# An audio tower on one core: the third pipeline step reordered, one odd blur tap moved to VectorE, and expert products paired in the middle steps

## The chip, the cores and the metric

One core of one Trainium2 chip runs the whole kernel. The metric is the device time of one execution in microseconds (us). A time of the profiled execution has its own span, from the first to the last instruction, and the device time around it.

## What is computed

For 32 sequences (`BATCH`) of 256 frames with 64 channels, in float32:

```
x = max_pool(x, window 2, stride 1); x = blur(x, taps 1/4 1/2 1/4); h = max_pool(x, window 2, stride 2)   # 128 frames
h = h + softmax(causal(Q K^T / 8)) V            # Q, K, V from layernorm(h)
xn = layernorm(h) * gamma + beta
logits = xn @ Wr + br; the two best of 8 experts get the softmax of their two logits as weights w
h = h + sum over e of w[e] * (gelu(xn @ W1[e] + b1[e]) @ W2[e] + b2[e])      # all 8 experts are computed
```

## The kernel before

The batch is cut into 8 tiles of 4 sequences, so that one tile is 512 columns (4 sequences by 128 frames). The input comes in 5 groups, the last three of 8 sequences each: group 4 serves tiles 6 and 7, and its pooled result `h_all` is needed for the first time by `moments_1(6)`. Each engine runs a program that is written out by hand, in order; an engine that waits on a semaphore holds everything behind it. There is no scheduler: the order of the calls is the order on the engine.

A tile passes through five stages, and the pipeline step k works on five tiles at once: `p = k` (first normalisation, scores), `t = k-1` (softmax and attention, second normalisation), `r = k-2` (routing logits, expert weights, first expert product), `d = k-3` (second expert product, weighting) and `o = k-4` (transposed back, added, stored). Steps up to k = 3 are written out one by one; steps 4 to 7 ("middle steps") are the function `step(k)` of each engine; then comes a written-out end.

What the names mean, by engine:

- **TensorE (PE).** `blur_even(g)`, `blur_odd_first(g)`, `blur_odd_rest(g)` (L886 to L912) are the blur as products with band matrices; the odd frames take two products into one bank. `up(r, e)` (L924) is x times W1 of expert e, as a high and a low part (L932, L933), into one of two banks `hidden[e % 2]`. So `up(r, e)` waits until `gelu(r, e-2)` has emptied its bank. `down(d, q)` (L935) is the second product of the expert pair q, two matmuls (four records in the trace), into `expert[q % 2]`; it waits until `combine` has emptied the bank two pairs back. `turn_x1`, `turn_probs`, `turn_x2`, `turn_w` and `close` are transposes; all but `turn_x1` and the late `close` share the one bank `turned`, and so wait for each other's readers. `turn_x2(t)` also waits for `take_w(t-1)` (L958), `close(o)` for the sum `y_sum` of GpSimd (L1044). `turn_w(r)` transposes the routing weights `w_sb`.
- **ScalarE (ACT).** `exps(t)`, `take_x1`, `take_probs`, `take_x2`, `take_u`, eight `gelu(r, e)` (L482), and `share_gap(r)`, a tanh of the gap between the two best logits, which waits for `rank(r)`. Exp and Gelu are in different tables: two table loads a step.
- **VectorE (DVE).** `pool_pairs` (first max), `take_even` and `pool_z` (middle blur tap of the even frames, second max), `moments_1`/`variance_1`, `smallest` (masked row minimum for the softmax), `residual`, `moments_2`, `scale_2`, `rank`/`choose`/`weigh` (the two best experts and their weights `w_sb`), `take_w` (weights out of `turned`, then SyncE sends them to HBM and back, spread over all partitions, as `w_bc`), `combine(d, q)` (L718, `yw = (expert + b2) * w_bc`), `take_v`, `finish`.
- **GpSimd (POOL).** `scale_1(n)` (L344, L338, L351: centred, 1/sqrt, scaled), `turn_spread_2(t)` (L358) and, behind a wait for `split2_ready`, the sum over the four pairs: `add_first`, `add_third` (L376, L381) and `add_last` (L388), which gives `y_sum`.
- **SyncE (SP).** `store(r-2)` stands ahead of `spread(r)` in its queue.

The order of step 3 on GpSimd and VectorE, on which much rests below:

```
POOL: scale_1(4), turn_spread_2(2), [wait split2 of tile 2], add_first(0), add_third(0), | add_last(0), scale_1(5) ...
DVE:  rank(1), take_even(4), pool_z(4), choose(1), moments_1(4), variance_1(4), take_v(3), residual(2), weigh(1),
      moments_2(2), combine(0,0), combine(0,1), take_w(1), scale_2(2), combine(0,2), combine(0,3), smallest(3)
```

Of the kernel before, what the change touches and what calls it, by code (L numbers as in the profile page):

```python
# [5 lines left out]
ALU = mybir.AluOpType  # L6
# [7 lines left out]
P = 128  # L14


def audio_tower(nc, x, band, rows, attn, w1, w1_cols, w2, out, w_dram):
    FRAMES, BATCH, C = x.shape
    T = FRAMES // 2
# [3 lines left out]
    TILES = BATCH // J  # L23
# [17 lines left out]
    with ExitStack() as ctx:  # L41
        ctx.enter_context(nc.allow_non_contiguous_dma(reason="biases of a few KiB, loaded once"))

        def sb(name, shape, dt=F32):
            return ctx.enter_context(nc.sbuf_tensor(name, shape, dt))

        def sem(name):
            return ctx.enter_context(nc.semaphore(name))
# [46 lines left out]

        x_sb = sb("x_sb", [P, 3, BATCH, C])
        y_all = sb("y_all", [P, 2, BATCH, C])
        z_even = [sb(f"z_even{i}", [P, 512]) for i in range(2)]
        h_all = sb("h_all", [P, BATCH, C])
        h2_all = sb("h2_all", [P, BATCH, C])  # L100
# [74 lines left out]
        y_ready = sem("y_ready")  # L175
        z_done = sem("z_done")
        z_even_ready = sem("z_even_ready")
        h_ready = sem("h_ready")
        stats1_ready = sem("stats1_ready")
        mom1_ready = sem("mom1_ready")  # L180
# [142 lines left out]
        def _(pool):  # L323
# [78 lines left out]
            scale_1(2)  # L402
            turn_spread_2(1)
            scale_1(3)
            for k in range(3, TILES):
                step(k)
            add_last(LAST - 3)
            turn_spread_2(LAST)
# [11 lines left out]
        def _(act):  # L420
# [67 lines left out]
            def step(k):  # L488
                p, t, r = k, k - 1, k - 2
                take_x2(r)  # L490
                exps(t)
                take_x1(p)
                take_probs(t)
                gelu(r, 0)
                gelu(r, 1)
                share_gap(r)
                take_u(p)
                for e in range(2, 6):
                    gelu(r, e)
                gelu(r, 6)  # L500
                gelu(r, 7)
# [37 lines left out]
            gelu(1, 1)  # L539
            share_gap(1)  # L540
            take_u(3)
            for e in range(2, E):
                gelu(1, e)
            for k in range(4, TILES):
# [25 lines left out]
        def _(dve):  # L570
# [15 lines left out]
            def take_even(g):  # L586
# [3 lines left out]
                                       scalar=taps_sb[:, 1:2], in1=BLUR_BANKS[g][0][:], op0=ALU.mult,  # L590
                                       op1=ALU.add).then_inc(z_even_ready, 1)

            def pool_z(g):
                lo, hi = GROUPS[g]
                width = (hi - lo) * C
                dve.wait_ge(z_done, 2 * g + 2)
                dve.wait_ge(z_even_ready, g + 1)
                V.tensor_tensor(h_all[:, lo:hi].rearrange("p b c -> p (b c)"), BLUR_BANKS[g][1][:, 0:width],
                                z_even[g % 2][:, 0:width], ALU.max).then_inc(h_ready, 1)
# [13 lines left out]
            def variance_1(n):  # L613
# [1 line left out]
                if n >= 1:  # L615
                    dve.wait_ge(rstd1_ready, n)
                V.tensor_scalar(ve1[:], mom1[:, :, 1], EPS, None, ALU.add).then_inc(ve1_ready, 1)  # L617

            def take_v(p):
                dve.wait_ge(v_done, p + 1)  # L620
                if p >= 2:
                    dve.wait_ge(attn_done, p - 1)
                V.tensor_copy(v_sb[p % 2][:, :, 0:C].rearrange("p (s i) c -> p i s c", s=2),
                              scores[:, 1, 2 * T:4 * T].rearrange("p (i s c) -> p i s c", i=2, s=2)).then_inc(v_ready, 1)

            def smallest(p):
                dve.wait_ge(scores_done, p + 1)
# [106 lines left out]
            def step(k):  # L734
                p, t, r, d, o = k, k - 1, k - 2, k - 3, k - 4
                if live(p + 1):
                    moments_1(p + 1)
                rank(r)
                if live(p + 1):
                    variance_1(p + 1)  # L740
                choose(r)
                combine(d, 0)
                take_v(p)
                if live(o):
                    finish(o)
                residual(t)
                weigh(r)
                moments_2(t)
                combine(d, 1)
                take_w(r)  # L750
                scale_2(t)
                combine(d, 2)
                combine(d, 3)
                smallest(p)
# [68 lines left out]
            scale_2(1)  # L823
            moments_1(3)
            variance_1(3)
            rank(0)
            choose(0)
            weigh(0)
            pool_pairs(4)
            take_w(0)  # L830
            smallest(2)
            rank(1)
            take_even(4)
            pool_z(4)
            choose(1)
            moments_1(4)
            variance_1(4)
            take_v(3)
            residual(2)
            weigh(1)  # L840
            moments_2(2)
            combine(0, 0)
            combine(0, 1)
            take_w(1)
            scale_2(2)
            combine(0, 2)
            combine(0, 3)
            smallest(3)
# [30 lines left out]
        def _(pe):  # L879
# [20 lines left out]
            def blur_odd_first(g):  # L900
                lo, hi = GROUPS[g]
                width = (hi - lo) * C
                if g >= 2:
                    pe.wait_ge(h_ready, g)
                MM(BLUR_BANKS[g][1][:, 0:width], blur[:, 2], y_all[:, 0, lo:hi].rearrange("p b c -> p (b c)"), start=True, stop=False,
                   skip_group_check=True)

            def blur_odd_rest(g):
                lo, hi = GROUPS[g]
# [25 lines left out]
            def down(d, q):  # L935
                pe.wait_ge(g_ready, E * d + 2 * q + 2)
                if d == 0 and q == 0:
                    pe.wait_ge(h_ready, 5)
                    pe.wait_ge(w2_in, 16)
                if d == LAST and q >= 2:  # L940
                    pe.wait_ge(least_ready, J * TILES)
                    pe.wait_ge(v_ready, TILES)
                elif PAIRS * d + q >= 2:
                    pe.wait_ge(yw_ready, PAIRS * d + q - 1)
                for half in range(2):
                    last = MM(pair_bank(d, q)[half * C:(half + 1) * C], w2_sb[:, 2 * q + half], g_sb[d % 2][2 * q + half][:],  # L946
                              start=True, stop=True)
                last.then_inc(expert_done, 1)
# [126 lines left out]
            def step(k):  # L1075
                p, t, r, d, o = k, k - 1, k - 2, k - 3, k - 4
                down(d, 0)
                down(d, 1)
                logits(r)
                up(r, 0)  # L1080
                turn_x1(p)
                up(r, 1)
                turn_probs(t)
                project(p)
                if live(o):
                    close(o)
                attend(t)
                down(d, 2)
                up(r, 2)
                up(r, 3)  # L1090
                score(p)
                turn_w(r)
                up(r, 4)
                up(r, 5)
                down(d, 3)
                up(r, 6)
                up(r, 7)
                turn_x2(t)
# [52 lines left out]
            score(2)  # L1151
            logits(1)
            up(1, 0)
            turn_w(0)
            up(1, 1)
            blur_even(4)
            blur_odd_first(4)
            turn_x1(3)
            turn_probs(2)
            blur_odd_rest(4)  # L1160
            project(3)
            attend(2)
            down(0, 0)
# [1 line left out]
            up(1, 2)  # L1165
            up(1, 3)
            score(3)
            turn_w(1)
            up(1, 4)
            up(1, 5)  # L1170
            down(0, 2)
            down(0, 3)
            up(1, 6)
            up(1, 7)
            turn_x2(2)
            for k in range(4, TILES):
# [78 lines left out]
```

## Time and profile before

| | us |
|---|---|
| median of 3 runs (lowest, highest) | 137.88 (137.63, 137.93) |
| device time of the profiled execution | 137.85 |
| its span, first to last instruction | 136.1 |
| busy: TensorE / VectorE / ScalarE / GpSimd | 128.6 / 105.9 / 87.4 / 57.4 |
| granted TensorE clock, whole span | 1.000 of full speed |
| length of a middle step, `turn_x2` to `turn_x2` (77.52 to 90.35) | 12.83 |

The busy times count how long instructions stood in an engine. The matmuls overlap each other in the trace: what one costs is the distance of the starts. Times of rows are us from the first instruction.

### The profile page before, as it was taken

Reading aid. Unit: us, or ns where it says so; the run is one execution under the profiler, and the core shown is the slowest. Engines: PE = TensorE matmul, PEld = TensorE weight load, DVE = VectorE, ACT = ScalarE, POOL = GpSimd, SP = SyncE. Lnnn points to the kernel's source line nnn. Section 1 sums busy time; section 2 is a strip of 40 time slices with the busy share of each in tenths; the row PEclk is TensorE's granted clock in tenths of the full one; section 3 lists DMA queues with packets and bytes.
Section 4 is the critical chain, followed back from the end, with each engine's and each line's share of the span. In section 5 each row is a group of like instructions: output and inputs, shape, how many; then the busy total and the mean of one; then the engine's idle time right before and its main releaser. Section 6 shows DMA issues by size and latency. Waiting matters only on the chain.

```text
span 136.1 us, 2552 instructions
## 1 busy us (share of the span) xinstructions
PE 128.6 (95%) x664; PEld 76.2 (56%) x664; DVE 105.9 (78%) x532; ACT 87.4 (64%) x160; POOL 57.4 (42%) x64
## 2 busy tenths in 40 slices
PE   6997999799989999999999999999999799979992
PEld 2384665566737444865595558546754655343462
DVE  3269888999995997698899979895987778674571
ACT  4012473678769548985998699779977894815300
POOL 3002752062600639704971584265028306442770
PEclk9999999999999999999999999999999999999999
DMA  3999600000007501920761092139004900956702
GB/s 66 329 222 393 254 5 0 5 0 0 0 5 200 113 9 29 242 77 5 175 143 39 18 244 51 41 86 223 9 7 120 211 21 7 216 136 163 184 5 77
DMA packets 9166, 14.05 MB, mean 103 GB/s; under 512 B 960, under 2 KB 3520, under 8 KB 9152
## 3 DMA queue, kind: packets, MB, share of 16 engines
q1 hardware_dynamic: 8432, 13.12, 36.3%
q10 hardware_dynamic: 720, 0.77, 2.6%
q8 instruction: 6, 0.10, 0.3%
q14 instruction: 8, 0.07, 0.2%
HBM read 12.70 MB, written 1.18 MB: 102 GB/s over the span
## 4 chain that ended last, share of the span: by engine, by line
PE 74%; DVE 14%; issue 5%; POOL 4%; ACT 1%; DVEq 0%; POOLq 0%
PE expert L946 21%; PE hidden L932 12%; PE hidden L933 9%; PE mixed L1013 4%; PE turned L884 4%; PE mixed L1027 2%; PE turned L999 2%; PE scores L987 2%; PE turned L960 2%; PE scores L975 2%; PE scores L977 2%; POOL rstd L338 1%; PE turned L1052 1%; PE expert L895 1%; PE scores L946 1%
## 5 line engine op out<-in xcount | busy, mean ns | idle before, releaser
L482 ACT ACTIVATE g_sb<-hidden,b_f 128x512 f32<-128x512 f32 x64 | 40.6, 684 | 18.2 <-PE hidden L933 18.1
L946 PE MATMUL expert<-g_sb,w_b 128*64 128x512 f32 x120 | 30.4, 610 | 0.5 <-DVE yw L718 0.5
L932 PE MATMUL hidden<-x2t,w_hi 128*128 128x512 f32 x64 | 29.0, 454 | 0.3 <-ACT g_sb L482 0.2
L933 PE MATMUL hidden<-x2t,w_lo 128*128 128x512 f32 x64 | 25.2, 394 | 0.0
L718 DVE SCALAR_TENSOR_TENSOR yw<-expert,w_b,w_bc 128x512 f32<-128x512 f32 x30 | 21.9, 747 | 4.0 <-PE expert L946 3.2
L932 PEld LDWEIGHTS hidden<-x2t,w_hi 128*128 128x128 f32 x64 | 12.1, 189 | 14.6 <-issue 13.4
L358 POOL TENSOR_TENSOR rstd<-ve,minus_half 128x4 f32<-128x4 f32 x8 | 8.1, 1009 | 28.7 <-DVE ve L657 28.7
L376 POOL TENSOR_TENSOR y<-yw 128x512 f32<-128x512 f32 x8 | 10.3, 1291 | 10.2 <-DVE split L668 8.3
L338 POOL TENSOR_TENSOR rstd<-ve,minus_half 128x4 f32<-128x4 f32 x8 | 9.1, 1136 | 9.8 <-DVE ve L617 9.8
L933 PEld LDWEIGHTS hidden<-x2t,w_lo 128*128 128x128 f32 x64 | 12.1, 190 | 0.8
L946 PEld LDWEIGHTS expert<-g_sb,w_b 128*64 128x64 f32 x120 | 6.8, 135 | 10.2 <-issue 7.0
L381 POOL TENSOR_TENSOR y<-y,yw 128x512 f32<-128x512 f32 x8 | 10.2, 1277 | 3.6 <-DVE yw L718 2.7
L344 POOL TENSOR_TENSOR centred<-h_all,mom 128x256 f32<-128x256 f32 x7 | 4.3, 616 | 17.4 <-DVE mom L610 17.4
L442 ACT ACTIVATE probs<-masked,least 128x128 f32<-128x128 f32 x32 | 10.2, 391 | 1.8 <-DVE least L633 1.7
L388 POOL TENSOR_TENSOR y_sum<-y,yw 128x512 f32<-128x512 f32 x7 | 8.9, 1272 | 3.7 <-DVE yw L718 2.9
L442 ACT ACT_TABLE_LOAD x6 | 7.7, 1283 | 1.9 <-DVE least L633 1.8
L1013 PE MATMUL mixed<-v_sb,probs_t 128*128 128x65 f32 x64 | 8.2, 271 | 0.7 <-ACT probs_t L460 0.7
L1013 PEld LDWEIGHTS mixed<-v_sb,probs_t 128*128 128x128 f32 x64 | 7.8, 192 | 1.5 <-ACT probs_t L460 1.5
L584 DVE TENSOR_TENSOR y_all<-x_sb 128x1024 f32<-128x1024 f32 (+1 forms) x5 | 5.5, 1096 | 3.9 <-DMA x_sb<-in_x 3.9
L482 ACT ACT_TABLE_LOAD x6 | 7.7, 1283 | 0.1
L633 DVE CUSTOM_DVE_ANT_0 masked<-scores,mask 128x128 f32<-128x128 f32 x32 | 7.3, 284 | 0.4 <-PE scores L987 0.3
L1027 PEld LDWEIGHTS mixed<-wr_hl,x2t 128*128 128x128 f32 x32 | 4.2, 190 | 5.3 <-issue 4.5
(145 smaller groups left out, 226.5 us busy)
## 6 DMA issues: line engine op xcount, KB each, us to landing
w_bc<-w_dram SPq DMA_DIRECT2D x30, 256.0 KB, 4.6
x_sb<-in_x SPq DMA_DIRECT2D x3, 768.0 KB, 7.6
out<-h_all SPq DMA_DIRECT2D x7, 128.0 KB, 1.9
x_sb<-in_x SPq DMA_DIRECT2D x2, 384.0 KB, 5.0
w_bc<-w_dram ACTq DMA_DIRECT2D x2, 256.0 KB, 5.5
w_cols_sb<-in_w_cols SPq DMA_DIRECT2D x1, 260.0 KB, 9.9
w_b<-in_w SPq DMA_DIRECT2D x1, 258.0 KB, 9.5
w_sb<-in_w SPq DMA_DIRECT2D x1, 256.0 KB, 6.1
```

The source lines that it names most:

```text
L338: nc.gpsimd.tensor_tensor(rstd1[n % 2][:], ve1[:], minus_half[:], ALU.pow).then_inc(rstd1_ready, 1)
L358: nc.gpsimd.tensor_tensor(rstd2[:], ve2[:], minus_half[:], ALU.pow).then_inc(rstd2_ready, 1)
L376: nc.gpsimd.tensor_tensor(y01[:], yw[0][:], yw[1][:], ALU.add).then_inc(sum_step, 1)
L381: nc.gpsimd.tensor_tensor(y012[:], y01[:], yw[2][:], ALU.add).then_inc(sum_step, 1)
L388: nc.gpsimd.tensor_tensor(y_sum[:], y012[:], yw[3][:], ALU.add).then_inc(sum_step, 1)
L442: nc.scalar.activation(probs[:, j], masked[:, j], ACT.Exp, bias=least[t % 2][:, j:j + 1], scale=-1.0).then_inc(probs_ready, 1)
L482: nc.scalar.activation(g_sb[r % 2][e][:], hidden[e % 2][:], ACT.Gelu, bias=b1_f[:, e:e + 1]).then_inc(g_ready, 1)
L718: V.scalar_tensor_tensor(out=yw[q][:], in0=pair_bank(d, q), scalar=b2_sb[:, q:q + 1], in1=w_bc[d % 2][:, q], op0=ALU.add, op1=ALU.mult).th ...
L932: MM(hidden[e % 2][:], w1_hi[:, e], x2t[r % 2][:], start=True, stop=False)
L933: MM(hidden[e % 2][:], w1_lo[:, e], x2t[r % 2][:], start=False, stop=True).then_inc(hidden_done, 1)
L946: last = MM(pair_bank(d, q)[half * C:(half + 1) * C], w2_sb[:, 2 * q + half], g_sb[d % 2][2 * q + half][:], start=True, stop=True)
L1013: last = MM(mixed[:, j * T:j * T + C + 1], probs_t[:, j], v_sb[t % 2][:, j], start=True, stop=True)
```

## The change

1. The last odd tap. For group 4, `blur_odd_rest(4)`, one 128 x 512 float32 product, goes away on TensorE. In its place VectorE computes `z_odd = tap * y_all[:, 1] + bank` and then takes the max of `z_odd` and `z_even`, both in SBUF (`pool_z_last`), where `pool_z(4)` took the max of PSUM and SBUF.
2. `take_v` for tiles 3 to 7 goes from VectorE to ScalarE (behind `take_u(3)` in step 3, behind `take_probs` in the middle steps).
3. Step 3 and what leads to it is reordered on VectorE, TensorE and GpSimd (below).
4. In the middle steps TensorE runs `down(d, 3)` right behind `down(d, 2)` rather than behind `up(r, 5)`; VectorE runs `combine(d, 1)` right behind `combine(d, 0)`, then `residual` and `moments_2`, and only then `finish` and `weigh`.

The core of the diff:

```diff
 # GpSimd
             scale_1(3)
-            for k in range(3, TILES):
+            turn_spread_2(2)
+            scale_1(4)
+            pool.wait_ge(split2_ready, 3)
+            add_first(0)
+            add_third(0)
+            for k in range(4, TILES):
                 step(k)
 # ScalarE, step(k); take_v(3) likewise behind take_u(3)
                 take_probs(t)
+                take_v(p)
                 gelu(r, 0)
 # VectorE
+            def pool_z_last():
+                g = len(GROUPS) - 1
+                lo, hi = GROUPS[g]
+                dve.wait_ge(z_done, 2 * g + 2)
+                V.scalar_tensor_tensor(out=z_odd[:], in0=y_all[:, 1, lo:hi].rearrange("p b c -> p (b c)"),
+                                       scalar=taps_sb[:, 1:2], in1=BLUR_BANKS[g][1][:], op0=ALU.mult,
+                                       op1=ALU.add).then_inc(z_odd_ready, 1)
+                dve.wait_ge(z_odd_ready, 1)
+                dve.wait_ge(z_even_ready, g + 1)
+                V.tensor_tensor(h_all[:, lo:hi].rearrange("p b c -> p (b c)"), z_odd[:], z_even[g % 2][:],
+                                ALU.max).then_inc(h_ready, 1)
...
                 combine(d, 0)
-                take_v(p)
+                combine(d, 1)
+                residual(t)
+                moments_2(t)
                 if live(o):
                     finish(o)
-                residual(t)
                 weigh(r)
-                moments_2(t)
-                combine(d, 1)
                 take_w(r)
...
             variance_1(3)
+            pool_pairs(4)
             rank(0)
+            smallest(2)
             choose(0)
             weigh(0)
-            pool_pairs(4)
             take_w(0)
-            smallest(2)
             rank(1)
             take_even(4)
-            pool_z(4)
-            choose(1)
-            moments_1(4)
-            variance_1(4)
-            take_v(3)
+            pool_z_last()
             residual(2)
-            weigh(1)
             moments_2(2)
             combine(0, 0)
             combine(0, 1)
+            scale_2(2)
+            choose(1)
+            weigh(1)
             take_w(1)
-            scale_2(2)
+            moments_1(4)
+            variance_1(4)
             combine(0, 2)
             combine(0, 3)
             smallest(3)
 # TensorE, step(k)
                 down(d, 2)
+                down(d, 3)
                 up(r, 2)
...
-                down(d, 3)
                 up(r, 6)
...
             up(1, 0)
+            blur_even(4)
+            turn_x1(3)
+            up(1, 1)
             turn_w(0)
-            up(1, 1)
-            blur_even(4)
+            turn_probs(2)
             blur_odd_first(4)
-            turn_x1(3)
-            turn_probs(2)
-            blur_odd_rest(4)
             project(3)
             attend(2)
             down(0, 0)
@@
             score(3)
-            turn_w(1)
             up(1, 4)
             up(1, 5)
             down(0, 2)
             down(0, 3)
             up(1, 6)
+            turn_w(1)
             up(1, 7)
             turn_x2(2)
```

With it `down(0, 0)` waits for `z_even_ready` 5 and `z_odd_ready` 1 in place of `h_ready` 5, and `blur_odd_first(4)` counts in `z_done`.

**TensorE, end of step 3.** `w_sb` is turned by `turn_w(1)`; `g_sb0_*` are the operands of `down(0, ..)`, `g_sb1_*` of `down(1, ..)`. Before, `turn_w(1)` has already run ahead of these rows:

```order
L946 MATMUL expert1<-g_sb0_6,w2_b2 64x512
L946 MATMUL expert1<-g_sb0_7,w2_b2 64x512
L932 MATMUL hidden0<-x2t1,w1_hi 128x512
L933 MATMUL hidden0<-x2t1,w1_lo 128x512
L932 MATMUL hidden1<-x2t1,w1_hi 128x512
L933 MATMUL hidden1<-x2t1,w1_lo 128x512
L960 MATMUL turned<-ident,split2 128x128 x4
```

and with the change:

```order
L963 MATMUL expert1<-g_sb0_6,w2_b2 64x512
L963 MATMUL expert1<-g_sb0_7,w2_b2 64x512
L948 MATMUL hidden0<-x2t1,w1_hi 128x512
L949 MATMUL hidden0<-x2t1,w1_lo 128x512
L1058 MATMUL turned<-ident,w_sb 32x128
L948 MATMUL hidden1<-x2t1,w1_hi 128x512
L949 MATMUL hidden1<-x2t1,w1_lo 128x512
L977 MATMUL turned<-ident,split2 128x128 x4
```

`turn_w(1)` moved from ahead of `up(1, 4)` to between `up(1, 6)` and `up(1, 7)`.

**VectorE, end of step 3, from `split2` of `scale_2(2)` on.** Before (`w_t` was written ahead of these rows, and `mom1` of tile 4 long before):

```order
L668 TENSOR_TENSOR split2<-xh2,split2 128x4x64
L718 SCALAR_TENSOR_TENSOR yw2<-expert0,w2_b2,w_bc0 128x512
L718 SCALAR_TENSOR_TENSOR yw3<-expert1,w2_b2,w_bc0 128x512
L633 ISA masked,least1<-scores,mask 128x128
L633 ISA least1 128x1
```

and with the change:

```order
L683 TENSOR_TENSOR split2<-xh2,split2 128x4x64
L701 MAX_INDEX which<-best,lg 128x8 x4
L704 TENSOR_TENSOR hot<-iota,which 128x64
L710 SCALAR_TENSOR_TENSOR hot_w<-tanh_gap,hot 128x64
L717 TENSOR_TENSOR w_sb<-hot_w 128x4x8
L724 TENSOR_SCALAR w_t<-turned 32x128
L626 BN_STATS stats1<-h_all 128x6 x4
L632 BN_AGGR mom1<-stats1 128x2 x4
L639 TENSOR_SCALAR ve1<-mom1 128x4
L733 SCALAR_TENSOR_TENSOR yw2<-expert0,w2_b2,w_bc0 128x512
L733 SCALAR_TENSOR_TENSOR yw3<-expert1,w2_b2,w_bc0 128x512
```

The weights of tile 1 (`w_sb`, `w_t`) and the moments of tile 4 (`mom1`) now stand behind `split2` and ahead of `combine(0, 2)` and `combine(0, 3)`.

**TensorE, middle step, between `down(d, 2)` and `turn_x2`** (here k = 4). Before, from the score product on:

```order
L987 MATMUL scores<-x1t,ut 128x128 x4
L1041 MATMUL turned<-ident,w_sb 32x128
L932 MATMUL hidden0<-x2t0,w1_hi 128x512
L933 MATMUL hidden0<-x2t0,w1_lo 128x512
L932 MATMUL hidden1<-x2t0,w1_hi 128x512
L933 MATMUL hidden1<-x2t0,w1_lo 128x512
L946 MATMUL expert1<-g_sb1_6,w2_b2 64x512
L946 MATMUL expert1<-g_sb1_7,w2_b2 64x512
```

and with the change, from the second half of `down(1, 2)` on:

```order
L963 MATMUL expert0<-g_sb1_5,w2_b2 64x512
L963 MATMUL expert1<-g_sb1_6,w2_b2 64x512
L963 MATMUL expert1<-g_sb1_7,w2_b2 64x512
L948 MATMUL hidden0<-x2t0,w1_hi 128x512
L949 MATMUL hidden0<-x2t0,w1_lo 128x512
L948 MATMUL hidden1<-x2t0,w1_hi 128x512
L949 MATMUL hidden1<-x2t0,w1_lo 128x512
L1004 MATMUL scores<-x1t,ut 128x128 x4
L1058 MATMUL turned<-ident,w_sb 32x128
L948 MATMUL hidden0<-x2t0,w1_hi 128x512
L949 MATMUL hidden0<-x2t0,w1_lo 128x512
```

Behind these rows stand `up(r, 5)`, `up(r, 6)`, `up(r, 7)` and `turn_x2` with nothing between them; before, `down(d, 3)` (`expert1<-g_sb1_6` and `_7`) stood between `up(r, 5)` and `up(r, 6)`.

## Rows read from the trace of the kernel before

**Rows 1.** The page's part 4, the chain that ended last.
```profile
PE 74%; DVE 14%; issue 5%; POOL 4%; ACT 1%; DVEq 0%; POOLq 0%
```
**Rows 2.** Timeline, TensorE, middle step 6: start, length, line, operation, count.
```profile
84.39 1.08 PE L946 MATMUL expert<-g_sb,w_b 128*64 128x512 f32 x4
85.40 0.50 PE L932 MATMUL hidden<-x2t,w_hi 128*128 128x512 f32 x1
...
87.53 0.39 PE L933 MATMUL hidden<-x2t,w_lo 128*128 128x512 f32 x1
...
87.99 0.40 PE L933 MATMUL hidden<-x2t,w_lo 128*128 128x512 f32 x1
...
90.35 0.60 PE L960 MATMUL turned<-ident,split 128*128 128x128 f32 x4
```
**Rows 3.** Timeline, ScalarE, the same step: `gelu(4, 4)` and `gelu(4, 5)`.
```profile
87.96 1.27 ACT L482 ACTIVATE g_sb<-hidden,b_f 128x512 f32<-128x512 f32 x2 [0.52 <-PE hidden L933]
```
**Rows 4.** Timeline of all engines, expert products of tile 0 with nothing between.
```profile
31.13 1.27 ACT L482 ACTIVATE g_sb<-hidden,b_f 128x512 f32<-128x512 f32 x2 [1.25 <-PE hidden L933]
...
31.97 0.47 PE L932 MATMUL hidden<-x2t,w_hi 128*128 128x512 f32 x1 [0.19 <-ACT g_sb L482]
```
**Rows 5.** Timeline, 14.0 to 17.2: `pool_pairs(2)` on VectorE meets `scale_1(1)` on GpSimd.
```profile
14.39 0.61 POOL L344 TENSOR_TENSOR centred<-h_all,mom 128x256 f32<-128x256 f32 x1 [3.06 <-DVE mom L610]
...
14.42 1.66 DVE L584 TENSOR_TENSOR y_all<-x_sb 128x1024 f32<-128x1024 f32 x1
...
14.96 2.00 POOL L338 TENSOR_TENSOR rstd<-ve,minus_half 128x4 f32<-128x4 f32 x1
```
**Rows 6.** Timeline of all engines, from the moments of tile 3 to `down(0, 0)`.
```profile
34.35 0.62 POOL L344 TENSOR_TENSOR centred<-h_all,mom 128x256 f32<-128x256 f32 x1 [2.49 <-DVE mom L610]
...
34.38 0.18 DVE L672 TENSOR_TENSOR lg_part<-mixed,br_f 128x32 f32<-128x32 f32 x1
...
35.51 0.21 ACT L486 ACTIVATE tanh_gap<-gap 128x8 f32<-128x8 f32 x1 [0.32 <-DVE gap L682]
...
36.54 0.48 PE L932 MATMUL hidden<-x2t,w_hi 128*128 128x512 f32 x1
...
36.99 1.22 DVE L584 TENSOR_TENSOR y_all<-x_sb 128x1024 f32<-128x1024 f32 x1
...
38.26 1.12 PE L895 MATMUL expert<-y_all,blur 128*128 128x512 f32 x2 [0.30 <-DVE y_all L584]
...
41.47 1.02 PE L911 MATMUL expert<-y_all,blur 128*128 128x512 f32 x2
...
44.14 1.94 PE L946 MATMUL expert<-g_sb,w_b 128*64 128x512 f32 x8
```
**Rows 7.** Timeline of all engines, step 3 and start of step 4.
```profile
43.95 0.60 DVE L604 BATCH_NORM_STATS2 stats<-h_all 128x6 f32<-128x64 f32 x4
...
45.04 0.62 POOL L344 TENSOR_TENSOR centred<-h_all,mom 128x256 f32<-128x256 f32 x1 [8.28 <-DVE mom L610]
...
46.76 0.61 POOL L351 TENSOR_TENSOR xh<-centred,rstd 128x256 f32<-128x256 f32 x1
...
49.24 0.27 DVE L709 TENSOR_SCALAR w_t<-turned 32x128 f32<-32x128 f32 x1
...
50.55 1.40 DVE L718 SCALAR_TENSOR_TENSOR yw<-expert,w_b,w_bc 128x512 f32<-128x512 f32 x2
50.71 1.30 POOL L376 TENSOR_TENSOR y<-yw 128x512 f32<-128x512 f32 x1 [1.65 <-DVE split L668]
...
52.36 1.94 PE L946 MATMUL expert<-g_sb,w_b 128*64 128x512 f32 x8
...
53.57 1.27 POOL L388 TENSOR_TENSOR y_sum<-y,yw 128x512 f32<-128x512 f32 x1
...
57.30 0.63 PE L1052 MATMUL turned<-ident,y_sum 128*128 128x128 f32 x4
```
**Rows 8.** Line L300 (weights to HBM): issue to landing, eight transfers.
```profile
DMA to landing us min/median/max: 1.4/1.4/3.0
```

More of the change, by code:

```diff
@@ L97, in audio_tower @@
         y_all = sb("y_all", [P, 2, BATCH, C])
+        z_odd = sb("z_odd", [P, 512])
         z_even = [sb(f"z_even{i}", [P, 512]) for i in range(2)]
@@ L177, in audio_tower @@
         z_even_ready = sem("z_even_ready")
+        z_odd_ready = sem("z_odd_ready")
         h_ready = sem("h_ready")
@@ L541, in _ @@
             take_u(3)
+            take_v(3)
             for e in range(2, E):
@@ L617, in variance_1 @@
                 V.tensor_scalar(ve1[:], mom1[:, :, 1], EPS, None, ALU.add).then_inc(ve1_ready, 1)
[L619 to L624, printed above, removed]
             def smallest(p):
@@ L904, in blur_odd_first @@
                     pe.wait_ge(h_ready, g)
-                MM(BLUR_BANKS[g][1][:, 0:width], blur[:, 2], y_all[:, 0, lo:hi].rearrange("p b c -> p (b c)"), start=True, stop=False,
-                   skip_group_check=True)
+                only = g == len(GROUPS) - 1
+                first = MM(BLUR_BANKS[g][1][:, 0:width], blur[:, 2], y_all[:, 0, lo:hi].rearrange("p b c -> p (b c)"), start=True,
+                           stop=only, skip_group_check=True)
+                if only:
+                    first.then_inc(z_done, 1)
             def blur_odd_rest(g):
@@ L937, in down @@
                 if d == 0 and q == 0:
-                    pe.wait_ge(h_ready, 5)
+                    pe.wait_ge(z_even_ready, 5)
+                    pe.wait_ge(z_odd_ready, 1)
                     pe.wait_ge(w2_in, 16)
```

## The prediction

> **What bounds the kernel now.** I read the chain that ended last first: three quarters of it are TensorE [rows 1]. Then the timeline of one middle step on TensorE: from `down(3, 2)` at 84.39 to `turn_x2(5)` at 90.35 the rows follow each other without a wait for another engine [rows 2]. So TensorE's order and what it must wait for set the time, and other engines matter only through what they make TensorE wait for. Two things keep it from waiting today. While ScalarE empties the two `hidden` banks (about 0.6 us a gelu, against 0.46 us for a product that refills one), TensorE runs `down(d, 3)`. And GpSimd sums the pairs of tile 0 from 50.71 on, so that `y_sum` is there at 54.84, 2.46 us ahead of its transpose at 57.30 [rows 7]. The change touches both. A saving must be one of TensorE's rows, as every instruction there is on the path.
>
> **Middle steps (k = 4 to 7), `down(d, 3)` moved.** I walk step 6 from 84.39. Four records of `down` last 1.08 us, eight 1.94 [rows 2, 6], so the second pair costs 0.86 behind the first, and up to there everything behind it comes 0.86 later: the low part of `up(4, 4)` at 87.53 + 0.86 = 88.39, that of `up(4, 5)` at 88.85, and TensorE is free for `up(4, 6)` at 89.08. But that one needs `gelu(4, 4)`. A gelu begins 0.43 after the low part (87.53 to 87.96), two in a row last 1.27 and one 0.68 (1.27 less the 0.59 between two starts) [rows 2, 3]: it runs 88.82 to 89.50, and TensorE takes 0.16 more to react (gelu from 31.13, so ended at 31.81; product at 31.97) [rows 4]. `up(4, 6)` starts at 89.66, a wait of 0.58. `gelu(4, 5)` ends 0.59 later, so `up(4, 7)` starts at 90.24 or 90.25; a product after a wait takes about 0.55, so `turn_x2` starts at 90.79 where it was 90.35: **+0.44 us a step**. Without the wait it would be 89.08 + 0.93 = 90.01, which is 0.34 less than now: the second switch from float32 products to the paired ones and back disappears. Those are the two ends, -0.34 and +0.44, and I take the upper one because ScalarE's pace stands in two places of the trace. In four steps: +1.75.
>
> The rest of these steps hides. `take_v` on ScalarE waits for the value projection and delays `gelu(r, 0)` by some 0.6 us, but `up(r, 2)`, which needs it, comes 0.86 later. On VectorE `combine(d, 1)` ends in time for `down(d, 3)`, and `finish` ahead of `weigh` makes `w_sb` ready about when `turn_w` comes (also 0.86 later); a miss is under 0.1 a step. `take_w` and the trip of the weights through HBM start about 0.7 later relative to the step, of which the longer step gives back most. I cost all of it at nothing, and up to +0.3 a step if one is not covered.
>
> **Up to `down(0, 0)`.** `pool_pairs(4)` moves ahead of `rank(0)`, to 34.38. At that very moment GpSimd begins `centred` of tile 3 (34.35) [rows 6]. The same pair met before: `centred` at 14.39, `pool_pairs(2)` at 14.42, and the max took 1.66 instead of 1.22, GpSimd's next instruction 2.00 [rows 5, 6]. So I count 1.66, next instruction at about 35.95, and `rank(0)` is 1.57 later than at 34.38. `share_gap(0)`, which stands ahead of `gelu(0, 6)` on ScalarE, goes from 35.51 to 37.08, and `up(1, 0)`, which needs that gelu, to 37.08 + 0.11 + 0.68 + 0.16 = 38.03, 1.49 later than 36.54 [rows 6]. Against it: the odd product that is removed (0.86; its row says 1.02 with the pipeline's end) and the waits that TensorE has in this stretch now, 0.3 to 0.5 for `y_all` ahead of 38.26 and some tenths for the exps, which no longer count. New is that `turn_probs(2)` waits for `turn_w(0)` and `take_w(0)`, about 0.7. The sum is near zero: `down(0, 0)` at 44.1 to 44.2, as now (44.14). Ends: 0.9 earlier, 0.6 later.
>
> The Trainium skill, "SBUF — State Buffer", section "SBUF: two separate sides", says that a VectorE operation with two SBUF inputs and a GpSimd operation that reads SBUF cannot run together, and that the later one blocks until the first has ended. The trace agrees (1.66 and 2.00 in rows 5). By it the move costs 0.44 more than the instruction alone; were it not so, the sum below would be 0.4 smaller.
>
> **The extra odd tap on VectorE** adds one `scalar_tensor_tensor` of 0.7 us, between `take_even` and the max. VectorE has it done around 43.3, ahead of `down(0, 0)`: nothing.
>
> **From `down(0, 0)` to `turn_x2(2)`.** `turn_w(1)` now stands behind `up(1, 6)`: TensorE reaches it at about 51.35 (44.15, plus 0.86 + 1.01 for the four downs, plus the ups, the score and the next four downs as now, plus 0.55 for `up(1, 6)`). VectorE has `w_sb` at about 51.2. The transpose (0.28) brings `take_w(1)` to 51.67, where it was 49.24: **+2.43**. `turn_x2(2)` waits for it: 51.67 + 0.27 + 0.05 = 52.0, +0.2.
>
> **Behind `take_w(1)` on VectorE** stand `moments_1(4)`, `variance_1(4)`, then `combine(0, 2)`. The stats start at 51.87; the first `combine` starts about 1.15 later (one `bn_stats` group to GpSimd's `centred` is 1.09: 43.95 to 45.04), at 53.03 instead of 50.55 [rows 7]. `down(1, 0)` needs it: 53.03 + 0.75 + 0.05 = 53.83 against 52.36, a TensorE wait of 1.47.
>
> **Behind `moments_1(4)` on GpSimd** stand `scale_1(4)`, and behind that the three adds. `centred` starts at 52.96; `scale_1` lasts 2.33 (45.04 to 46.76 + 0.61), the adds 4.13 (50.71 to 53.57 + 1.27) [rows 7]: `y_sum` at 59.42 to 59.5, and `close(0)`, 57.30 now, starts at about 59.55: **+2.25**, in which the 1.47 are contained. By the meeting of rows 5 the short SBUF operations of `rank(2)` and `choose(2)` can fall into the adds: up to +0.3. Nothing later gives this back: TensorE has no wait in the middle steps now.
>
> **Sum.** 137.85 (the profiled execution; the median is 137.88) + 2.25 + 1.75 = 141.85. I say **141.8 us**. The last middle step may give 0.1 less, since behind it ScalarE and not TensorE leads.
>
> **Rivals.**
> 1. *The gelus do not hold TensorE*, and pairing saves 0.34 a step: 137.85 + 2.25 - 1.36 = 138.7. For it speaks that TensorE shows no gelu wait in the middle steps; against it that the wait appears at 31.97, where ups follow ups. Chance 0.09.
> 2. *The adds are in time*, and `down(1, 0)` alone waits: 137.85 + 1.47 + 1.75 = 141.1; with `down(0, 0)` earlier by 0.9 it is 140.2. Chance 0.12.
> 3. *The weights are late too.* One of eight trips to HBM took 3.0 instead of 1.4 [rows 8]. If tile 0's does, `combine(0, 0)` (some 47.3 by my walk, 46.5 without the transfer) moves by 1.6, and with it `weigh(1)`: up to 143.4. Likewise a late `combine` or `turn_w` in each middle step, four times 0.3: 143.0. Chance 0.12.
> 4. *Faster than before.* VectorE's reordered step 3 runs early enough that `y_sum` is there at 57.3 minus what TensorE gains, and pairing saves its 0.34. Then the removed product and pairing count: 137.85 - 0.86 - 1.36 = 135.6. It decides at `take_w(1)`: it would have to start by about 49.4, but its transpose stands behind eight downs and five ups after `down(0, 0)`. Chance 0.04.
> 5. The effects cancel within what can be measured (a gain from pairing of 0.34 a step with a third of the delay): 0.02.
>
> **How the numbers follow.** The forecast has 0.61. The range reaches down to rival 2's early form and up to rival 3: 140.1 to 143.3; rivals 1, 4 and 5 lie outside. About 0.2% (0.3 us) is what a measurement of this kernel can tell from no change. Slower by more than that: 0.94, within: 0.02, faster: 0.04.
>
> **What would show it.** In the profile of the changed kernel: `pool_pairs(4)` with about 1.66 and GpSimd's 1/sqrt with about 2.0; `take_w(1)` near 51.7; the second wait of GpSimd's `centred` for the moments long, the adds behind it; `close(0)` with a wait for GpSimd near 59.5; in each middle step an `up` with a wait for `g_sb` of about 0.6 and a length of step of about 13.3. I am wrong if steps 5 to 7 are no longer than 12.83, or if `close(0)` finds `y_sum` done.

## The result, and the profile after

| | before | changed |
|---|---|---|
| median (lowest, highest), 4 runs each, us | 137.75 (137.48, 137.93) | 142.92 (142.09, 143.48) |
| ratio, 95% interval | | 1.0372 [1.0314, 1.0429] |
| device time of the profiled execution, its span | 137.85, 136.1 | 143.48, 141.7 |
| granted TensorE clock over the span, profiled execution | 1.000 | 0.986 |

The change costs 5.2 us; 4.0 were forecast, and the range (140.1 to 143.3) holds the median. The profiled execution is the slowest of the four, and its clock of 0.986 is the lowest of them (a second run has it too); the fastest, 142.09, ran at 0.999.

**Up to `down(0, 0)`.** The timeline of all engines (start, length, engine, line, operation, count, idle time before and who ended it):

```profile
34.04 0.62 POOL L346 TENSOR_TENSOR centred<-h_all,mom 128x256 f32<-128x256 f32 x1 [2.49 <-DVE mom L632]
34.07 1.66 DVE L593 TENSOR_TENSOR y_all<-x_sb 128x1024 f32<-128x1024 f32 x1
...
34.61 1.99 POOL L340 TENSOR_TENSOR rstd<-ve,minus_half 128x4 f32<-128x4 f32 x1
...
36.78 0.21 ACT L493 ACTIVATE tanh_gap<-gap 128x8 f32<-128x8 f32 x1 [1.90 <-DVE gap L697]
...
37.70 0.47 PE L948 MATMUL hidden<-x2t,w_hi 128*128 128x512 f32 x1 [0.92 <-ACT g_sb L489]
...
38.25 1.45 PE L908 MATMUL expert<-y_all,blur 128*128 128x512 f32 x2
...
39.77 0.77 PE L948 MATMUL hidden<-x2t,w_hi 128*128 128x512 f32 x1
...
44.98 1.94 PE L963 MATMUL expert<-g_sb,w_b 128*64 128x512 f32 x8
```

`pool_pairs(4)` meets `centred` as in rows 5 and takes the same 1.66; `share_gap(0)` waits 1.90 for `rank(0)`, which now stands behind it; TensorE stands for 0.92 before `up(1, 0)`. All that was forecast. What comes then was not: the blur product takes 1.45 where it took 1.12 [rows 6], the high part of `up(1, 1)` takes 0.77 (0.48 for that of `up(1, 0)` in rows 6), and `down(0, 0)` is 0.84 later than in the kernel before, not level. The same stretch by windows (window, then busy us of each engine, PEclk the granted clock, 1.00 being 2.4 GHz and 0.50 being 1.2 GHz):

```profile
core 0: us, PE busy (x) PEld busy (x) DVE busy (x) ACT busy (x) POOL busy (x), PEclk, DMA share, GB/s
36.00:37.00 1.00, 0.58 (x4) 0.52 (x4) 0.93 (x10) 0.22 (x2) 0.87 (x2) 1.00 0.00 0
37.00:38.00 1.00, 0.29 (x1) 0.30 (x2) 1.00 (x14) 1.00 (x2) 0.34 (x1) 1.00 0.00 0
38.00:39.00 1.00, 1.00 (x4) 0.56 (x3) 0.80 (x5) 0.98 (x2) 0.00 (x0) 0.85 0.00 0
39.00:40.00 1.00, 1.00 (x4) 0.51 (x3) 0.00 (x0) 0.99 (x3) 0.00 (x0) 0.50 0.00 0
40.00:41.00 1.00, 1.00 (x4) 0.40 (x3) 0.00 (x0) 1.00 (x4) 0.00 (x0) 0.50 0.00 0
41.00:42.00 1.00, 0.58 (x3) 0.42 (x3) 0.70 (x5) 0.09 (x1) 0.00 (x0) 0.50 0.03 8
42.00:43.00 1.00, 1.00 (x6) 0.70 (x5) 0.97 (x7) 0.49 (x1) 0.00 (x0) 0.94 0.07 16
```

TensorE is busy for 0.87 of the 2 us before 38, and from shortly before 39 to about 42 it runs at half clock.

**Step 3 to step 4**, timelines of VectorE, GpSimd and TensorE, the rows that answer to rows 7:

```profile
52.98 0.28 DVE L724 TENSOR_SCALAR w_t<-turned 32x128 f32<-32x128 f32 x1 [0.38 <-PE turned L1058]
53.19 0.58 DVE L626 BATCH_NORM_STATS2 stats<-h_all 128x6 f32<-128x64 f32 x4
...
54.30 1.41 DVE L733 SCALAR_TENSOR_TENSOR yw<-expert,w_b,w_bc 128x512 f32<-128x512 f32 x2
```

```profile
54.27 0.61 POOL L346 TENSOR_TENSOR centred<-h_all,mom 128x256 f32<-128x256 f32 x1 [5.75 <-DVE mom L632]
...
56.55 1.27 POOL L378 TENSOR_TENSOR y<-yw 128x512 f32<-128x512 f32 x1
...
59.39 1.26 POOL L390 TENSOR_TENSOR y_sum<-y,yw 128x512 f32<-128x512 f32 x1
```

```profile
55.20 1.94 PE L963 MATMUL expert<-g_sb,w_b 128*64 128x512 f32 x8 [1.17 <-DVE yw L733]
...
60.71 0.66 PE L1069 MATMUL turned<-ident,y_sum 128*128 128x128 f32 x4 [0.46 <-POOL y_sum L390]
```

The chain is the forecast one, link by link: `take_w(1)`, the moments of tile 4, `combine(0, 2)` for which `down(1, 0)` waits 1.17, and `scale_1(4)` and the three adds, for which `close(0)` waits another 0.46. `close(0)` is 3.41 later than in the kernel before.

**Middle steps.** TensorE, step 4, and the starts of `turn_x2`:

```profile
66.67 0.40 PE L949 MATMUL hidden<-x2t,w_lo 128*128 128x512 f32 x1
67.47 0.47 PE L948 MATMUL hidden<-x2t,w_hi 128*128 128x512 f32 x1 [0.41 <-ACT g_sb L489]
...
68.59 0.60 PE L977 MATMUL turned<-ident,split 128*128 128x128 f32 x4
...
81.93 0.60 PE L977 MATMUL turned<-ident,split 128*128 128x128 f32 x4
...
95.27 0.60 PE L977 MATMUL turned<-ident,split 128*128 128x128 f32 x4
...
108.72 0.60 PE L977 MATMUL turned<-ident,split 128*128 128x128 f32 x4
```

`up(2, 6)` starts 0.80 after the low part of `up(2, 5)`, where an unhindered one follows after 0.23: the wait of 0.57 that was forecast (the row itself counts 0.41 of it as idle). Steps 5 to 7 last 13.34, 13.34 and 13.45 us instead of 12.83.

### The profile page after: what moved, and what is told of

Same layout as the page of the kernel before. It is cut to its first block, busy times and chain, and to the rows that moved or that the text cites. A ratio compares the mean times of both kernels' runs of the same rounds, so it can differ in the third digit from the quotient of the medians.

```text
span 141.7 us, 2550 instructions
## 1 busy us (share of the span) xinstructions
PE 128.5 (91%) x662; PEld 76.2 (54%) x662; DVE 106.4 (75%) x528; ACT 89.3 (63%) x165; POOL 58.1 (41%) x64
## 4 chain that ended last, share of the span: by engine, by line
PE 41%; DVE 5%; DMA 5%; POOL 3%; ACT 2%; issue 2%; SPq 0%; DVEq 0%; POOLq 0%
PE expert L963 13%; PE hidden L948 8%; PE hidden L949 5%; DMA w_bc<-w_dram 3%; PE mixed L1030 3%; DMA w_dram<-w_t 2%; PE mixed L1044 2%; ACT g_sb L489 1%; PE scores L1004 1%; PE turned L977 1%; PE scores L963 1%; PE turned L1069 1%; DVE yw L733 1%; PE mixed L1069 1%; PE turned L1016 1%
## 5 line engine op out<-in xcount | busy, mean ns | idle before, releaser
L948 PE MATMUL hidden<-x2t,w_hi 128*128 128x512 f32 x64 | 29.6, 463 | 2.8 <-ACT g_sb L489 2.7
L963 PE MATMUL expert<-g_sb,w_b 128*64 128x512 f32 x120 | 29.5, 606 | 1.6 <-DVE yw L733 1.6
L360 POOL TENSOR_TENSOR rstd<-ve,minus_half 128x4 f32<-128x4 f32 x8 | 8.1, 1009 | 35.8 <-DVE ve L672 35.8
L340 POOL TENSOR_TENSOR rstd<-ve,minus_half 128x4 f32<-128x4 f32 x8 | 10.1, 1259 | 9.3 <-DVE ve L639 9.3
L467 ACT ACTIVATE probs_t<-turned 128x512 f32<-128x512 f32 x8 | 4.8, 597 | 4.9 <-PE turned L1016 4.9
```

Of the source, the lines that this page charges most:

```text
L340: nc.gpsimd.tensor_tensor(rstd1[n % 2][:], ve1[:], minus_half[:], ALU.pow).then_inc(rstd1_ready, 1)
L360: nc.gpsimd.tensor_tensor(rstd2[:], ve2[:], minus_half[:], ALU.pow).then_inc(rstd2_ready, 1)
L948: MM(hidden[e % 2][:], w1_hi[:, e], x2t[r % 2][:], start=True, stop=False)
```

## Experiments

Every ratio is against runs of the kernel before on the same chip, whose medians were 137.86 to 137.98. The ratios are estimated over the single runs and differ from the quotient of the two medians by up to 0.4%.

### The two halves apart

**x_mid**: only part 4 and the `take_v` of the middle steps.

```diff
 # kernel before, step(k): ScalarE / VectorE / TensorE
+                take_v(p)                 # ScalarE, behind take_probs(t)
...
                 combine(d, 0)
-                take_v(p)
+                combine(d, 1)
+                residual(t)
+                moments_2(t)
                 if live(o):
                     finish(o)
-                residual(t)
                 weigh(r)
-                moments_2(t)
-                combine(d, 1)
...
                 down(d, 2)
+                down(d, 3)
...
-                down(d, 3)
```

> The kernel before with the change's middle steps (4 to 7) alone; step 3 as before. Theory: TensorE waits for the gelus. In the changed kernel the steps measured 13.34, 13.34 and 13.45 us where they were 12.83, and each has an up with a wait of 0.4 for g_sb. So four times 0.5 = 2.0: 137.75 + 2.0 = 139.7 us, steps of 13.3. Rival (pairing saves two switches a step and the delay of the changed kernel comes from step 3 alone): 137.75 - 4 x 0.34 = 136.4.

Measured: 139.85 us, 1.0139 [1.0113, 1.0164]. Each of the four steps has its `up` with a wait of 0.40 for `g_sb`; `turn_x2` starts at 65.21, 78.53, 91.87 and 105.21, so steps 5 to 7 take 13.32 to 13.34. The forecast mechanism stands alone here, +1.9 us; the rival falls.

**x_step3**: the changed kernel with the `step(k)` of before on ScalarE, VectorE and TensorE (the diff above, reversed).

> The changed kernel with the middle steps of before on all engines: parts 1 and 3 of the change alone (take_v(3) on ScalarE). Theory (the two halves add up): 142.9 - 2.0 = 140.9 with the clock's dip, 140.0 without; steps 5 to 7 of 12.83, close(0) at 59.5 to 60.7 with a wait for GpSimd. Rival (part of the loss in step 4 is the new middle order): under 139.5.

Measured: 140.96 us, 1.0234 [1.0197, 1.027]; the one run with a clock of 1.000 took 139.91, the three with 0.984 to 0.988 took 140.91 to 141.50. `down(1, 0)` waits 1.16 for `yw`, `close(0)` 0.46 for `y_sum` in the profile of the run at 1.000, and the steps behind are 12.83 again.

```profile
59.30 0.66 PE L1076 MATMUL turned<-ident,y_sum 128*128 128x128 f32 x4 [0.46 <-POOL y_sum L390]
```

The halves add up: 1.9 + 3.0 = 4.9 against 5.2 by the medians, and at full clock 1.9 + 2.0 = 3.9 against 4.3 (139.91 over 137.92, and 142.09 over 137.75).

### What in the middle steps costs it

**x_pair**: the kernel before with `down(d, 3)` behind `down(d, 2)` and, on VectorE, `combine(d, 1)` behind `combine(d, 0)`; nothing else moved.

```diff
                 combine(d, 0)
+                combine(d, 1)
                 take_v(p)
...
                 moments_2(t)
-                combine(d, 1)
```

> The kernel before with down(d, 3) behind down(d, 2) on TensorE and combine(d, 1) behind combine(d, 0) on VectorE in the middle steps, nothing else: take_v stays on VectorE, finish and weigh in their old places. Theory (ScalarE's gelus hold TensorE once no down stands between up(r, 5) and up(r, 6)): steps of 13.3, an up with a wait of 0.4, 139.8 us as in x_mid. Rival (take_v on ScalarE and the late weights lengthen the step): 12.5 a step, 136.6.

Measured: 139.97 us, 1.0156 [1.0136, 1.0175], steps of 13.26 with the same wait:

```profile
89.39 0.40 PE L933 MATMUL hidden<-x2t,w_lo 128*128 128x512 f32 x1
90.19 0.47 PE L932 MATMUL hidden<-x2t,w_hi 128*128 128x512 f32 x1 [0.40 <-ACT g_sb L482]
```

13.26 is 12.83 + 0.43, the forecast 0.44 almost to the hundredth. The medians give 2.1 us, more than four times 0.43; the profiled execution (139.27) is the shortest of the six. The 0.07 a step that x_mid has on top stands at `turn_w` in its rows: `w_sb` is ready at 89.03 and `turn_w` starts at 89.08, while in x_pair it is ready 1.7 us before `turn_w`. The medians of the two kernels (139.85 and 139.97) do not resolve it.

**x_pair_half**: x_pair, with `gelu(r, 4)` and `gelu(r, 5)` of the middle steps on 128 of 512 columns. The kernel leaves out the rest of these gelus.

```diff
+                cols = slice(0, 128) if 2 <= r <= 5 and e in (4, 5) else slice(0, N)
-                nc.scalar.activation(g_sb[r % 2][e][:], hidden[e % 2][:], ACT.Gelu, ...
+                nc.scalar.activation(g_sb[r % 2][e][:, cols], hidden[e % 2][:, cols], ACT.Gelu, ...
```

> As x_pair, but gelu(r, 4) and gelu(r, 5) of the middle steps compute 128 of their 512 columns (the rest keeps old values; this part of the computation is left out). TensorE's work is the same. Theory: with these gelus some 0.3 shorter each the wait before up(r, 6) shrinks from 0.4 to 0.1 and that before up(r, 7) goes: steps of about 12.9, 138.1. If it shrinks by more than that, the pairing's own saving shows: down to 12.5 a step, 136.6. Rival (not the gelus): 13.3 a step, 139.8.

Measured: 138.39 us, 1.0029 [1.0007, 1.0052]. The wait is gone from the rows:

```profile
88.93 0.39 PE L935 MATMUL hidden<-x2t,w_lo 128*128 128x512 f32 x1
89.40 0.48 PE L934 MATMUL hidden<-x2t,w_hi 128*128 128x512 f32 x1
```

The distance of the two starts shrinks from 0.80 to 0.47 (0.23 is unhindered), `turn_x2` starts at 64.73, 77.56, 90.42 and 103.30, so steps 5 to 7 take 12.83 to 12.88 again, and 1.6 of the 2.1 us come back. The remaining 0.5 lies at the end of the kernel: the last `close` starts at 130.67 (130.53 before), but the last `combine` has waited 2.09 for `w_bc`, and TensorE then waits 0.34 for GpSimd's sum; why `w_bc` came late there is open. TensorE's work was not touched, so what the pairing costs in the middle steps is ScalarE's pace. Its own saving of 0.34 a step did not appear: 0.24 was left between the two starts, and the product behind the gap follows 0.09 later than in a packed row.

**x_unpair**: the changed kernel with `down(d, 3)` back behind `up(r, 5)`.

> The changed kernel with down(d, 3) put back behind up(r, 5) in the middle steps; all else changed. Theory: the pairing on TensorE alone costs the 0.5 a step, VectorE's and ScalarE's new order nothing: 142.9 - 2.0 = 140.9 us and steps of 12.83. Rival (take_v on ScalarE and the late w_sb cost it): no faster than 142.9, steps of 13.3.

Measured: 144.08 us, 1.0467 [1.0414, 1.0519], slower than the changed kernel. Both theory and rival missed: taking back the part that costs 0.5 a step made each step 0.45 longer (`turn_x2` at 81.54 and 95.33, 13.79 apart). Two new waits stand in step 5:

```profile
75.95 0.48 PE L948 MATMUL hidden<-x2t,w_hi 128*128 128x512 f32 x1 [0.25 <-ACT g_sb L489]
...
78.29 0.28 PE L1058 MATMUL turned<-ident,w_sb 128*32 128x128 f32 x1 [0.41 <-DVE w_sb L717]
```

The first is `up(r, 2)` on `gelu(r, 0)`, which `take_v` now holds up; the second is `turn_w` on `w_sb`, now behind `finish`. These are the items that the prediction costed at nothing because `down(d, 3)` covers them, with the cover taken away. Start to start against the kernel before, the first and the products packed behind it make up 0.40 of the 0.96, the second and the product behind it 0.55.

**x_tap_v** separates the first of them: x_tap (below) with `take_v` of the middle steps on ScalarE.

> x_tap with take_v of the middle steps on ScalarE and no other change. Theory (without the pairing take_v holds gelu(r, 0), and up(r, 2) waits for it, some 0.25 a step as in x_unpair): 137.1 + 1.0 = 138.1. Rival (hidden, and VectorE is relieved): 137.1 or less.

Measured: 138.66 us, 1.0053 [1.0021, 1.0085], against 137.12 for x_tap: +1.5, 0.4 a step, with the wait of 0.25 of `up(r, 2)` in every middle step (steps of 13.25). The sign was as expected; the size was half as much again: from `down(d, 2)` to `up(r, 2)` the starts are 0.32 further apart than in x_tap (1.33 against 1.01; the row counts only 0.25 of it as idle), and the four products behind it take another 0.08.

### What in step 3 costs it

**x_adds**: `add_first(0)` ahead of `scale_1(4)` on GpSimd.

```diff
             turn_spread_2(2)
-            scale_1(4)
             pool.wait_ge(split2_ready, 3)
             add_first(0)
+            scale_1(4)
             add_third(0)
```

> The changed kernel with add_first(0) ahead of scale_1(4) on GpSimd (add_third(0) stays behind it). Theory: y_sum comes 1.4 earlier (60.65 to 59.25), but close(0) then follows TensorE's own work, which is only 0.46 behind because down(1, 0) has waited 1.17 for combine(0, 2): 142.9 - 0.45 = 142.45. Rival (GpSimd's chain is the whole delay of step 4): -1.4, 141.5.

Measured: 142.74 us, 1.0386 [1.0328, 1.0444]; the two runs with a clock of 1.000 took 141.92 and 142.43, hardly less than the 142.09 of the changed kernel's run at 0.999. `close(0)` waits no more (59.14, no idle time), but `turn_w(1)` now waits 0.83 for `w_sb`, where it waited 0.32: `hot` of `choose(1)` takes 0.84 instead of 0.23, as it falls into `add_first(0)`. The expected 0.45 did not come back.

```profile
51.65 0.28 PE L1058 MATMUL turned<-ident,w_sb 128*32 128x128 f32 x1 [0.83 <-DVE w_sb L717]
```

**x_moments**: `moments_1(4)` and `variance_1(4)` ahead of `combine(0, 0)`.

```diff
             moments_2(2)
+            moments_1(4)
+            variance_1(4)
             combine(0, 0)
...
             take_w(1)
-            moments_1(4)
-            variance_1(4)
             combine(0, 2)
```

> The changed kernel with moments_1(4) and variance_1(4) ahead of combine(0, 0) on VectorE, where it stands idle for 1.24 us for w_bc. Theory: combine(0, 2) and with it down(1, 0) come 1.1 earlier, its wait of 1.17 on TensorE goes; GpSimd has scale_1(4) done before the adds and y_sum no longer holds close(0) (0.46): 142.0 to 142.9 less 1.6, 140.4 to 141.3. Rival (the delay of step 4 is not the moments' place): no faster than 141.8.

Measured: 142.93 us, 1.0402 [1.0335, 1.0469]; its one run at full clock (0.999) took 142.35. The expectation missed: `down(1, 0)` follows at once (54.34) and `close(0)` too (59.29), and the time is the same. The rows say where it went, first VectorE and GpSimd, then TensorE; the same two VectorE instructions of the changed kernel come last:

```profile
49.23 0.84 DVE L676 TENSOR_TENSOR xh<-h_all,rstd 128x256 f32<-128x256 f32 x1
...
51.45 0.84 DVE L704 TENSOR_TENSOR hot<-iota,which 128x64 f32<-128x64 f32 x1
```

```profile
49.18 0.61 POOL L353 TENSOR_TENSOR xh<-centred,rstd 128x256 f32<-128x256 f32 x1
50.94 1.27 POOL L378 TENSOR_TENSOR y<-yw 128x512 f32<-128x512 f32 x1 [1.15 <-DVE split L683]
```

```profile
52.94 0.28 PE L1058 MATMUL turned<-ident,w_sb 128*32 128x128 f32 x1 [1.54 <-DVE w_sb L717]
```

```profile
49.99 0.42 DVE L676 TENSOR_TENSOR xh<-h_all,rstd 128x256 f32<-128x256 f32 x1
...
51.79 0.23 DVE L704 TENSOR_TENSOR hot<-iota,which 128x64 f32<-128x64 f32 x1
```

`xh` of `scale_2(2)` meets GpSimd's `xh` and takes 0.84 instead of 0.42; `hot` meets the first add and ends when that ends. Together 1.0 us, right on the way to `w_sb(1)`, for which `turn_w(1)` waits 1.54 where it waited 0.32. That takes up the 1.17 of `down(1, 0)`. The 0.46 of `close(0)` goes by `turn_x2(3)`, as `combine(1, 0)` waits 1.11 for `w_bc` and `turn_w(2)` 0.26 for `w_sb`. So moving work forward on GpSimd cost as much as it freed. In the changed kernel the long idle time of GpSimd (5.75 before `centred`) had kept VectorE's way clear.

**x_rank_first**: `rank(0)` ahead of `pool_pairs(4)`.

> The changed kernel with rank(0) ahead of pool_pairs(4) on VectorE. Theory: pool_pairs(4) no longer meets centred(3) on GpSimd (1.22 instead of 1.66), share_gap(0) is back at 35.2, TensorE has no idle 0.9 us and its clock stays at 1.000, and take_w(0) comes 1.4 earlier: 142.0 - 1.4 = 140.6. Rival (only the 0.44 of the meeting counts): 141.5. Rival (none of this decides, since later waits take it): 142.0.

Measured: 140.76 us, 1.0213 [1.0179, 1.0247], 2.2 less than the changed kernel and as expected:

```profile
34.62 1.01 POOL L340 TENSOR_TENSOR rstd<-ve,minus_half 128x4 f32<-128x4 f32 x1
...
35.08 1.22 DVE L593 TENSOR_TENSOR y_all<-x_sb 128x1024 f32<-128x1024 f32 x1
35.20 0.21 ACT L493 ACTIVATE tanh_gap<-gap 128x8 f32<-128x8 f32 x1 [0.30 <-DVE gap L697]
```

The max is back at 1.22, the tanh comes 1.6 earlier, `down(0, 0)` is at 42.45, and no run was granted less than 0.997. Against x_warm below, which keeps the order of the changed kernel at full clock (141.96), it is 1.2 faster; this much is the order alone, and the other 1.0 the clock. The rows agree: from `score(2)` to `down(0, 0)` it takes 42.45 - 35.11 = 7.34, x_warm 44.06 - 35.56 = 8.50.

### The half clock

**x_warm**: four bf16 products into the unused bank `turned` between `logits(1)` and `up(1, 0)`.

```diff
             logits(1)
+            keep_warm(4)
             up(1, 0)
```

> The changed kernel with four bf16 products (128 x 512, into the bank turned, which nobody needs there) between logits(1) and up(1, 0), where TensorE stands idle for 0.9 us until gelu(0, 6). Theory: the half clock of 38.9 to 42.1 follows this idle stretch; filled, the clock stays at 1.000 in every run, although work is added: about 142.0 us (142.92 less 0.9, what the one run of the changed kernel with clock 0.999 gave: 142.09). Rival (the dips of the clock have another cause): dips as often as before, 142.9.

Measured: 141.96 us, 1.0286 [1.0267, 1.0305]: with added work 1.0 us faster than the changed kernel, `up(1, 0)` where it was relative to the scores (38.14), and clocks of 0.997 to 1.000 in all four runs. The two kernels ran on different chips, but against the changed kernel's own run at 0.999 (142.09) the difference is gone, as it should be if the clock makes it.

**x_blur_first**: useful work in the same gap, `blur_even(4)` ahead of `up(1, 0)`.

> The changed kernel with blur_even(4) ahead of up(1, 0), so that the idle 0.9 us before up(1, 0) holds useful work. Theory: no dip of the clock; TensorE reaches turn_w(0) 0.8 earlier, take_w(0) too, and down(0, 0) comes at about 43.3; but turn_probs(2) still waits for the exps (40.7), so only 0.1 to 0.3 of the 0.8 stays: 141.8. Rival (the walk's stretch is additive): 141.2.

Measured: 141.79 us, 1.0296 [1.0259, 1.0333], clocks of 0.996 to 0.998. It stays within 0.2 of x_warm: of the 0.9 that TensorE gains nearly all is lost waiting for the exps (0.67 before `turn_probs(2)`).

Counted over the runs: in the five kernels that leave the idle stretch before `up(1, 0)` as the change makes it (the changed one, x_unpair, x_adds, x_step3, x_moments) 12 of 20 runs had a mean clock below 0.99; in the three that fill or avoid it (x_warm, x_blur_first, x_rank_first) none of 12, and in the kernel before none of the 36 beside them (lowest 0.994). On one and the same chip it was 6 of 8 (x_step3, x_moments) against 0 of 4 (x_rank_first) and 0 of 10 (before). The fall itself was seen in one profile only, that of the changed kernel; that it lies at the same place in the other eleven runs is inferred from this count.

### The odd tap alone

**x_tap**: the kernel before with part 1 only, `pool_z_last()` in the place of `pool_z(4)` and no `blur_odd_rest(4)`.

> The kernel before with the last odd tap on VectorE alone (part 1 of the change), every order as before. Theory: blur_odd_rest(4) stands on TensorE's path at 41.47, project(3) behind it waits for take_x1 until about 41.7 instead of starting at 42.33: -0.6, and no later wait takes it: 137.1. Rival (hidden: something else sets down(0, 0) or the weights' transfer takes it back): 137.75, no change. Second rival (VectorE's 0.7 more delays residual(2) and what follows): 138.4.

Measured: 137.12 us, 0.9953 [0.9936, 0.9971], ten runs. It beats both kernels.

```profile
40.12 1.11 PE L1017 MATMUL turned<-ident,probs 128*128 128x128 f32 x4
41.27 0.70 PE L993 MATMUL scores<-x1t,wuv 128*128 128x256 f32 x2
```

`project(3)` follows the transposes directly, and `z_odd` on VectorE hides as forecast. From `score(2)` to `turn_x2(2)` it takes 50.89 - 35.02 = 15.87, the kernel before 51.83 - 35.43 = 16.40: a saving of 0.53, less than the 0.86 of the product, as expected, since `take_x1` sets the start of `project(3)`. The ratio says 0.65 (0.4 to 0.9); the medians alone are 0.86 apart.

## Why the prediction was right, and where it was off

- **Middle steps, +0.44 each, from ScalarE's pace.** Right in mechanism, place and size: 0.43 in x_pair, 0.5 in the change itself (13.34 against 12.83). The walk from two gelu rows and one reaction time was enough. The end that was not taken (-0.34) showed in no run, as none freed `up(r, 6)` wholly.
- **"The rest of these steps hides."** Right, and x_unpair shows on what it hung: uncovered, `take_v` and the late `w_sb` cost 0.96 a step between them. Covered, the late `w_sb` still cost 0.07, and a miss under 0.1 had been allowed for.
- **Up to `down(0, 0)`, taken as zero.** As a sum this held at full clock, and the two sides of it can be told apart: the reordered stretch without `pool_pairs(4)` ahead of `rank(0)` gains 1.4 (7.34 in x_rank_first against 8.71), and that move costs 1.2 (8.50 in x_warm). But this is also the term that was mis-sized. From the start of the scores (`score(2)`, 35.43 before, 35.09 after) to `down(0, 0)` the kernel before takes 8.71, and x_unpair, whose order is the same up to there and whose clock was 1.000, takes 43.82 - 35.31 = 8.51. The profiled execution of the changed kernel takes 44.98 - 35.09 = 9.89. The 1.4 more are the half clock behind the idle stretch, and the prediction had worked that stretch out (1.49 of delay for `up(1, 0)`) without asking what it does to the clock.
- **`close(0)`, +2.25.** Counted from the scores: 57.30 - 35.43 = 21.87 before, 59.42 - 35.31 = 24.11 in x_unpair, so +2.24; 25.62 with the half clock. From `down(0, 0)` to `close(0)` 15.4 were forecast (44.15 to 59.55) and 15.4 to 15.8 measured in all seven kernels that keep this stretch or move only `add_first(0)`, against 13.16 before. The prediction calls the 1.47 of `down(1, 0)` a wait, but worked it out as a delay against 52.36, which contains the +0.2 of `turn_x2(2)`; measured in x_unpair are 1.67 of delay from the scores (18.60 against 16.93) and 1.17 of idle time. Which of the moved calls carries the 2.4 between `down(0, 0)` and `close(0)` is read from the rows and not shown by a run: x_adds and x_moments each took a wait away and met the next one, and no run put `turn_w(1)` and `take_w(1)` back.
- **The meeting of `pool_pairs(4)` with GpSimd.** Forecast 1.66 and about 2.0, measured 1.66 and 1.99; without it 1.22 and 1.01 (x_rank_first). By the Trainium skill, "SBUF — State Buffer", "SBUF: two separate sides", the later of such a pair blocks until the first ends; the 0.84 of `hot` in x_moments, which ends with the add beside it, agrees. One pair in x_rank_first does not: GpSimd's 1/sqrt on 128x4 runs from 34.62 to 35.63, the max starts within it at 35.08 and takes its plain 1.22. So the price is paid beside `centred`, `xh` and the adds, and not beside every GpSimd instruction. A move of the whole block, rather than this price alone, is what x_rank_first undid.
- **Rivals.** "The gelus do not hold TensorE" falls with x_pair_half. "The adds are in time" falls with the wait of 0.46. "The weights are late too" did not take place as it was put: tile 0's write to HBM took 1.46 (issued 41.53, the next transfers 42.99) and not 3.0. `combine(0, 0)` waits 1.24 for `w_bc`, of which the walk had 0.8, and `turn_w(1)` waits 0.3 for `w_sb`.
- **Sum.** 4.0 forecast. At full clock 4.3 in the changed kernel's one such run (142.09), 4.1 in x_warm (141.96 against 137.86) and 3.9 from the two halves; 5.2 with the clock's share. That the median still lies in the range is in part luck: the upper end was put at 143.3 for a slow trip of the weights, which did not come, and the clock, which was not thought of, filled that room.

What stays open: why the dip comes in some runs and not in others of the same kernel, which nothing here varied, and the split of the 2.4 above.

## What to carry to other kernels

When an engine's order fills another's waits, ask of each moved instruction what it was standing in front of: `down(d, 3)` was not in the way of the ups, it was the time in which ScalarE emptied their banks. A part that costs time may also be the cover of a second one, so undoing it alone can make things worse. And where VectorE and GpSimd hold each other up, moving work of one into its idle time is not free: look first at what it will meet, and count the wait if the VectorE instruction has two operands in SBUF.

## What the runs showed of the hardware that was not expected

- After an idle stretch of 0.92 us (TensorE busy for 0.87 of 2 us) the granted clock fell to 0.50, 1.2 GHz, for about 3 us in the profiled execution of the changed kernel, and with it `up(1, 1)`'s high part took 0.77 instead of 0.48. Four bf16 products whose result nobody reads made the median 1.0 us lower (x_warm).
- The same idle stretch left the clock at 1.00 in the profiled executions of x_unpair and x_step3. So the fall can follow it and need not.
- A VectorE operation as small as 128 x 64 (`hot`, 0.23) took 0.84 beside an add on GpSimd, while a max on 128 x 1024, started within a GpSimd 1/sqrt on 128 x 4, took its plain 1.22.
